# First taps of a depthwise convolution on ScalarE, an earlier x_dbl and evenly spread chunk statistics, in an eight-core Mamba and S6 kernel

## The chip, the cores and the metric

The program runs on the eight cores of one Trainium2 chip. The two images of the batch go to four cores each; all four cores of an image do the whole first layer and the state part of the second, and each then finishes a quarter of the output. The metric is the device time in microseconds (us) of the slowest core. TensorE is called PE in the rows, VectorE DVE, ScalarE ACT, GpSimd POOL and SyncE SP.

## The reference

For x of shape (2, 96, 96, 96), two layers of the same form, x + f(group_norm(x)):

```python
# layer 0
xz = einsum('bchw,ce->bhwe', gn(x), W_in) + b_in;  xx, z = split(xz)
xc = silu(depthwise_conv3x3(xx) + b_dw)                # 192 channels
xl = concat([flat, flat, flipped, flipped])            # 4 x 192 = 768 channels, L = 9216
x_dbl = xl @ W_x                                       # dt_r (6), B (16), C (16)
delta = softplus(dt_r @ W_delta + b_delta)
h_t = exp(delta_t * A) * h_(t-1) + delta_t * u_t * B_t # 768 channels x 16 states
y_t = h_t . C_t + D * u_t
out = (layer_norm(y1 + y2 + y3 + y4) * g + b) * silu(z) @ W_out
# layer 1: one gated scan over four directions, merge, gate, projection
```

## The kernel before

The kernel is written engine by engine; an engine runs its own list of instructions in order and meets the others only at semaphores. Three stages matter here.

**The front (0 to about 155 us).** The projection `xx` of the 64 channels above 128, both image halves, and of the lower half of the first 128 channels is made by TensorE ten and ten bands at a time (`project`) and copied to SBUF by ScalarE (`copy_projection`). VectorE runs the nine taps of the convolution over it, in place, in five pieces (`TAP_PIECES`: 12, 12 and 24 rows of set 0, then 12 and 36 rows of set 1; a row has 96 elements). Tap 0 is a `tensor_scalar`, taps 1 to 8 are `scalar_tensor_tensor`, each waiting for the tap before through `tap_added`. The other half of the first 128 channels goes through TensorE: 12 blocks of four rows (`conv_rows(r)`, r = 0 to 11), each as 27 matmuls on numbers split in a high and a low part. ScalarE makes the high part of a block (`high_rows`), GpSimd makes the low part of blocks 0 and 1, VectorE that of blocks 2 to 11 (`low_rows`), put between its taps by the table `LOW_ROWS_AFTER`, whose keys number the taps 9 * piece + tap. At block 7 (`DELTA_ROWS`) the first chunk's x_dbl and delta are made between the blocks. When the taps are done, VectorE finishes the softplus of chunk 0 (`first_softplus`), times u, in three pairs, and the first dt*u*B (`dbu`).

**The scans.** The 9216 positions are 18 chunks of 512 (`NCH`); a chunk has 16 steps, one for each state (`STEPS`, `g`), and a step has six scans of 128 channels x 512 (`KT`). For each scan ScalarE writes `decay(g, k)` into one of two PSUM banks, so that decay k waits until scan k-2 is done; GpSimd makes dt*u*B in two halves of three (`state`), at most three steps ahead, and after every second step copies the carries (`keep_carry`), for which it waits on the scans of the step before; VectorE scans. TensorE turns the states, ScalarE scales them by C, TensorE adds them. The next chunk's x_dbl (`start_xdbl`, `add_to_xdbl`, `finish_xdbl`) is made four steps ahead; that of chunk 1 falls before step 0. It waits until all six dt of the chunk before are ready, because delta of the chunk before used the same bank; for chunk 1 delta lay in other banks. ScalarE's list before step 0 holds, in this order, `reverse_rest(1)`, `copy_xdbl(1)`, `copy_c(1)`, `decay(0, 0)`, the absolute value of delta(1, 0), `decay(0, 1)`.

**The closing (about 2275 to 2347 us).** 18 units (half a chunk and its mirror) go through a pipeline in turns, written by `turns`: in turn t each engine does its stages for unit t minus the stage's lag. TensorE: `turn_sums` (lag 0), `project_out` (5), `turn_back` (2). ScalarE: `scale_norm` (3), `normalise` (1), `one_over_deviation` (0). GpSimd: `gate` (4). VectorE: `shift` (1, writes the tile `nm` that `normalise` waits for), `token_statistics` (0), `add_residual` (5), `statistics` (5). `statistics` does nothing for an even unit, and for an odd one two `bn_stats` of 96x512 over the two chunks that are now complete. SyncE loads y and z of the next chunk pairs (768 KB each) four pairs ahead at most and stores the two finished chunks in between. Then the group norm of layer 1 needs all of the statistics, and layer 1 follows.

## Time and profile before

| what | us |
|---|---|
| median of 3 runs | 2746.7 (2745.97 to 2759.74) |
| the profiled execution, its own time | 2734.46 |
| its span on the slowest core (core 5) | 2732.6 |
| spans of the eight cores | 2721.9 to 2732.6 (core 7: 2731.5) |
| busy over the span, core 5 | DVE 94%, ACT 86%, PE 83%, POOL 82% |

The profiled execution is one run; its span is the time from the first to the last instruction of one core, and 1.9 us lie around it. Busy shares are means over all stages: in the scans VectorE and GpSimd are both busy nearly throughout, in the front and the closing each engine has its own waits. A row of the timeline gives start, duration and the instruction, with a count where several like it follow one another, and in brackets the idle time ahead of it and what ended it.

### The profile page before, as it was taken

How to read it: one execution, taken by the hardware profiler on the slowest of the kernel's cores; microseconds unless marked ns; L12 is line 12 of the kernel's file. 1: busy time of each engine (PE TensorE's matmuls, PEld its weight loads, DVE VectorE, ACT ScalarE, POOL GpSimd, SP SyncE). 2: the span in 40 equal slices, each digit the busy share in tenths (PEclk: the TensorE clock that was granted, in tenths of full speed). 3: DMA queues.
4: the chain of work that ended last, by engine and by line, in shares of the span. 5: the costliest groups of instructions: out<-in, count | busy, mean ns of one | idle time of the engine just before them, and what ended most of it. 6: DMA issues, size and time to landing. Idle time of an engine off the chain costs nothing. (4 is left out here: it accounts for less than half of the span.)

```text
span 2732.6 us, 43392 instructions; the slowest of 8 cores (2721.9 to 2732.6 us)
## 1 busy us (share of the span) xinstructions
PE 2267.1 (83%) x13640; PEld 1661.2 (61%) x13640; DVE 2575.7 (94%) x2473; ACT 2343.9 (86%) x3905; POOL 2249.5 (82%) x895
## 2 busy tenths in 40 slices
PE   7978888888888888888888888888888667888699
PEld 3656666666666666666666666666666555544488
DVE  7999999999999999999999999999999997799953
ACT  5679999998999999999999999999999888577731
POOL 2069999999999999999999999999999994442230
PEclk9999999999999999999999999999999999997599
DMA  4431211221121111112111120211211325345840
GB/s 118 118 101 44 70 44 55 55 52 51 52 66 36 63 59 44 55 48 74 59 62 59 51 78 32 74 57 49 65 47 57 86 101 179 100 172 187 279 127 12
DMA packets 71610, 214.43 MB, mean 78 GB/s; under 512 B 11532, under 2 KB 16534, under 8 KB 70423
## 3 DMA queue, kind: packets, MB, share of 16 engines
q1 hardware_dynamic: 67012, 198.34, 22.8%
q0 software_dynamic: 3392, 12.98, 1.5%
q8 instruction: 113, 1.85, 0.3%
q14 instruction: 113, 0.93, 0.1%
q10 hardware_dynamic: 980, 0.34, 0.1%
HBM read 135.70 MB, written 75.92 MB: 77 GB/s over the span
## 5 line engine op out<-in xcount | busy, mean ns | idle before, releaser
L844 POOL TENSOR_TENSOR arena<-arena 128x1536 f32<-128x1536 f32 x575 | 1975.3, 3552 | 118.4 <-DVE arena L1389 118.4
L1414 DVE TENSOR_TENSOR_SCAN arena<-banks,carry,arena 128x512 f32<-128x512 f32 x1728 | 2045.7, 1257 | 15.1 <-ACT banks L1093 12.4
L1783 PE MATMUL banks<-cst,arena 128*128 128x128 f32 x10584 | 1351.2, 276 | 355.5 <-DVE arena L1414 169.2
L1783 PEld LDWEIGHTS banks<-cst,arena 128*128 128x128 f32 x10584 | 1169.2, 141 | 774.6 <-DVE arena L1414 571.4
L1093 ACT ACTIVATE banks<-arena,aneg 128x512 f32<-128x512 f32 x1728 | 1195.9, 692 | 109.8 <-DVE arena L1414 105.9
L1105 ACT ACTIVATE arena<-banks,cct 128x384 f32<-128x384 f32 x1152 | 650.8, 565 | 6.2 <-PE banks L1783 5.1
L1778 PE MATMUL banks<-arena,cst 128*128 128x512 f32 x612 | 314.9, 597 | 0.7 <-ACT arena L1016 0.7
L823 POOL TENSOR_TENSOR arena<-arena 128x1024 f32<-128x1024 f32 x51 | 125.6, 2463 | 0.0
L1519 DVE TENSOR_TENSOR_SCAN arena<-arena 128x768 f32<-128x768 f32 x66 | 118.5, 1819 | 3.8 <-ACT arena L1220 1.8
L1709 PE MATMUL banks<-arena,wdl 97*128 97x512 f32 x216 | 111.2, 598 | 1.4 <-ACT arena L1027 0.8
L1924 PE MATMUL banks<-arena 96*128 96x384 f32 x288 | 108.5, 533 | 3.9 <-DVE arena L1499 3.9
L1910 PE MATMUL banks<-arena,cst 128*128 128x480 f32 (+1 forms) x192 | 77.3, 564 | 37.9 <-DVE arena L1519 37.3
L1968 PE MATMUL banks<-y_hi,w 128*128 128x384 f32 x384 | 104.1, 343 | 3.3 <-DVE y_low L1557 2.4
L1257 ACT CAST y_hi<-arena 128x384 fp32r<-128x384 f32 x48 | 24.5, 513 | 86.7 <-DVE arena L1566 70.3
L1778 PEld LDWEIGHTS banks<-arena,cst 128*128 128x128 f32 x612 | 92.9, 192 | 2.6 <-ACT arena L1016 1.5
L1924 PEld LDWEIGHTS banks<-arena 96*128 96x128 f32 x288 | 60.1, 212 | 48.7 <-issue 13.5
L1337 DVE SCALAR_TENSOR_TENSOR arena<-arena,taps 128x1152 f32<-128x1152 f32 (+2 forms) x40 | 87.6, 2190 | 1.1
L905 POOL TENSOR_TENSOR arena<-arena 128x384 f32<-128x384 f32 x24 | 32.4, 1359 | 66.8 <-ACT arena L1206 66.8
L1910 PEld LDWEIGHTS banks<-arena,cst 128*128 128x128 f32 x192 | 40.1, 273 | 75.0 <-issue 73.9
L1220 ACT COPY arena<-arena 128x1536 f32<-128x1536 f32 x24 | 68.3, 2846 | 12.1 <-DVE arena L1519 12.0
L1566 DVE SCALAR_TENSOR_TENSOR arena<-banks,b1s,arena 128x384 f32<-128x384 f32 x48 | 28.7, 612 | 50.0 <-PE banks L1949 39.0
L1968 PEld LDWEIGHTS banks<-y_hi,w 128*128 128x128 f32 x384 | 70.9, 191 | 5.5 <-DVE w L1571 4.1
(184 smaller groups left out, 1814.4 us busy)
## 6 DMA issues: line engine op xcount, KB each, us to landing
arena<-bc_d SPq DMA_DIRECT2D x144, 512.0 KB, 3.9
h_d<-arena SPq DMA_DIRECT2D x96, 384.0 KB, 2.4
y_d<-arena SPq DMA_DIRECT2D x17, 768.0 KB, 6.7
arena<-y_d SPq DMA_DIRECT2D x17, 768.0 KB, 5.9
arena<-u_d SPq DMA_DIRECT2D x35, 256.0 KB, 3.2
z_d<-arena SPq DMA_DIRECT2D x27, 256.0 KB, 3.0
arena<-z_d SPq DMA_DIRECT2D x9, 768.0 KB, 7.8
arena<-u_d SPq DMA_DIRECT2D x34, 128.0 KB, 3.7
```

The source lines that it names most:

```text
L823: pool.tensor_tensor(du[:, m % 2, ks, :], dt[:, m % 2, ks, :], u_of(m, pair), ALU.mult).then_inc(du_ready, 2)
L844: pool.tensor_tensor(dbu[:, g % DBU_RING, ks, :], du[:, c % 2, ks, :], b, ALU.mult).then_inc(dBu_ready, 1)
L1093: act.activation(DA[k % 2][:, :], dt[:, c % 2, k, :], ACT.Exp, scale=aneg[:, n * KT + k:n * KT + k + 1]) \
L1105: act.activation(sc[:, use % SC_RING, :], P[b % 2][:, 0:UC], ACT.Copy, scale=cct[:, c % 3, b, n:n + 1]) \
L1414: dve.tensor_tensor_scan(h[:, g % H_RING, k, :], DA[k % 2][:, :], dbu[:, g % DBU_RING, k, :], carry[:, n, k:k + 1], ALU.mult, ALU.add).the ...
L1519: dve.tensor_tensor_scan(l_h[:, n % HRING, :], a, v, start, ALU.mult, ALU.add).then_inc(l1_scanned, 1)
L1709: pe.matmul(delta_bank(m, i)[:, :], wdl[:, i * 128:(i + 1) * 128], xd[0:97, :], start=True, stop=True) \
L1778: pe.matmul(delta_bank(m, i)[:, :], ident, part[:, i % 2, :], start=False, stop=True, skip_group_check=True) \
L1783: return pe.matmul(to, of, ident, start=first, stop=True, is_transpose=True, skip_group_check=True)
L1910: mm = pe.matmul(to[:, at:at + n_], ident, of, start=True, stop=True)
L1924: pe.matmul(bank[i % 2 * 3 + j][:, 0:R4], l_w[:, w * 128:(w + 1) * 128], xr[:, r * R4:(r + 1) * R4], start=True, stop=True).then_inc(l1_ps ...
L1968: mm = pe.matmul(bank[j][:, 0:TM], w, y, start=(n + i == 0), stop=(n == 2 * NDIR - 1 and i == 2))
```

## The change

- **x_dbl of chunk 1.** `start_xdbl(1)` waits for z and u, no longer for dt of chunk 0. ScalarE's list before step 0 becomes: decay(0,0), decay(0,1), reverse_rest(1), decay(0,2), decay(0,3), copy_xdbl(1), decay(0,4), copy_c(1), decay(0,5), and then the absolute value and the exponential of delta(1, 0).
- **Tap 0 of pieces 1 to 4** is made by ScalarE (`multiply_first_tap`): piece 1 after `copy_projection(6)`, piece 2 in row block 0, piece 3 in row block 2, piece 4 in row block 3. VectorE waits on `first_tap` and does taps 1 to 8 there.
- **The low rows** stand at other taps; those of block 11 come after the first pair of chunk 0's softplus.
- **Closing.** The two `bn_stats` of a chunk pair are made one in each of the two turns that follow, ahead of the residual; the last pair's two come behind the turns.

```diff
-LOW_ROWS_AFTER = {19: 2, 22: 3, 25: 4, 28: 5, 33: 6, 36: 7, 38: 8, 41: 9, 43: 10, 44: 11}
+LOW_ROWS_AFTER = {19: 2, 21: 3, 24: 4, 28: 5, 33: 6, 37: 7, 38: 8, 42: 9, 44: 10}
+FIRST_TAP_AT = {0: 2, 2: 3, 3: 4}
...
+        def taps_until(n):
+            return 9 + 8 * n
...
-                        sp.wait_ge(tap_added, 9 * len(TAP_PIECES))
+                        sp.wait_ge(tap_added, taps_until(len(TAP_PIECES) - 1))
...
+            def multiply_first_tap(n):
+                set_, first, last, projections = TAP_PIECES[n]
+                act.activation(p_ac[set_][:, first:last, :], p_x2[:, set_, first:last, 0:W], ACT.Copy, scale=taps[:, set_, 0:1]) \
+                    .then_inc(first_tap, 1)
...
             for i in range(1, XB):
                 copy_projection(i)
+                if i == TAP_PIECES[1][3]:
+                    act.wait_ge(projection_copied, TAP_PIECES[1][3])
+                    act.wait_ge(taps_in, 16 * BIAS_LOADS)
+                    multiply_first_tap(1)
...
                     for c in z_with(r2 * 2 + q):
                         silu_z(c)
+                    if r2 * 2 + q in FIRST_TAP_AT:
+                        multiply_first_tap(FIRST_TAP_AT[r2 * 2 + q])
...
             act.preload_act_table_set("natural_log_exp_and_others")
+            decay(0, 0)
+            decay(0, 1)
+            reverse_rest(1)
+            decay(0, 2)
+            decay(0, 3)
+            copy_xdbl(1)
+            decay(0, 4)
+            copy_c(1)
+            decay(0, 5)
             for g in STEPS:
...
-                if made := piece(g, XDBL_AT):
+                if (made := piece(g, XDBL_AT)) and made[0] > 1:
                     reverse_rest(made[0])
...
             for n, (set_, first, last, projections) in enumerate(TAP_PIECES):
                 dve.wait_ge(projection_copied, projections)
-                for tap in range(9):
-                    add_tap(set_, tap, first, last - first, 9 * n + tap)
+                wait(dve, first_tap, n)
+                for tap in range(1 if n else 0, 9):
+                    add_tap(set_, tap, first, last - first, taps_until(n) - 9 + tap)
...
             for pair in range(PAIRS):
                 first_softplus(pair)
                 first_times_u(pair)
+                if pair == 0:
+                    low_rows(NR // 2 - 1)
...
+            def chunk_statistics(j, i):
+                chunk = (met[j], NCH - 1 - met[j])[i]
+                dve.wait_ge(x1_ready, 4 * (j + 1))
+                dve.bn_stats(bnst[:, chunk * 6:(chunk + 1) * 6], xr[:, chunk * T:(chunk + 1) * T])
+
             def statistics(u):
-                if u % 2:
-                    dve.wait_ge(x1_ready, 2 * (u + 1))
-                    for chunk in (unit(u)[0], NCH - 1 - unit(u)[0]):
-                        dve.bn_stats(bnst[:, chunk * 6:(chunk + 1) * 6], xr[:, chunk * T:(chunk + 1) * T])
+                if u >= 2:
+                    chunk_statistics(u // 2 - 1, u % 2)
-            turns([(SHIFT, shift), (STATS, token_statistics), (RESIDUAL, add_residual), (RESIDUAL, statistics)])
+            turns([(SHIFT, shift), (STATS, token_statistics), (RESIDUAL, statistics), (RESIDUAL, add_residual)])
+            for i in range(2):
+                chunk_statistics(MID - 1, i)
...
             def start_xdbl(m):
-                wait(pe, dt_ready, KT * m)
                 if m == 1:
                     pe.wait_ge(z_silu, Z_TILES)
+                else:
+                    wait(pe, dt_ready, KT * m)
```

## Rows read from the trace of the kernel before

**Rows 1.** Spans and granted TensorE clock of the cores.
```profile
core 7: 2731.5 us, clock 0.976
```

**Rows 2.** GpSimd's timeline, start of the scans: start us, us, instruction.
```profile
155.00 17.01 POOL L844 TENSOR_TENSOR arena<-arena 128x1536 f32<-128x1536 f32 x5 [118.43 <-DVE arena L1389]
```

**Rows 3.** GpSimd's waits, 155 to 200 us, core 5: total, times, longest.
```profile
POOL carry L830 <- DVE arena L1414: 3.7, 2, 3.4
```

**Rows 4.** The same of core 7.
```profile
POOL carry L830 <- DVE arena L1414: 2.7, 2, 2.4
```

**Rows 5.** GpSimd's timeline at the end of chunk 3: dBu of step 63.
```profile
616.73 6.92 POOL L844 TENSOR_TENSOR arena<-arena 128x1536 f32<-128x1536 f32 x2
```

**Rows 6.** VectorE's timeline there: the first scan of step 63.
```profile
620.34 1.28 DVE L1414 TENSOR_TENSOR_SCAN arena<-banks,carry,arena 128x512 f32<-128x512 f32 x1 [0.32 <-issue]
```

**Rows 7.** TensorE's clock there, core 5: stretch, busy of each engine, PEclk, DMA share.
```profile
621.60:631.80 10.20, 9.59 (x44) 8.70 (x43) 6.78 (x7) 5.46 (x10) 10.20 (x5) 0.50 0.20 53
```

**Rows 8.** VectorE's waits from 619 to 640 us, core 5.
```profile
DVE arena L1414 <- ACT banks L1093: 4.8, 3, 2.3
```

**Rows 9.** The same of core 7.
```profile
DVE arena L1414 <- ACT banks L1093: 1.2, 3, 0.8
```

**Rows 10.** First taps of pieces 1 to 4: group of a line, busy us, mean ns.
```profile
L1334 DVE TENSOR_SCALAR arena<-arena,taps 128x1152 f32<-128x1152 f32 (+2 forms) x4 | 5.1, 1266 | 0.0
```

**Rows 11.** VectorE's timeline in the front.
```profile
99.11 7.66 DVE L1337 SCALAR_TENSOR_TENSOR arena<-arena,taps 128x3456 f32<-128x3456 f32 x2
...
123.36 0.77 DVE L1357 TENSOR_TENSOR x_rows_lo<-arena,x_rows_hi 97x588 fp32r<-97x588 f32 x1 [4.47 <-ACT x_rows_hi L987]
...
132.86 0.77 DVE L1357 TENSOR_TENSOR x_rows_lo<-arena,x_rows_hi 97x588 fp32r<-97x588 f32 x1 [1.15 <-ACT x_rows_hi L987]
...
159.55 1.28 DVE L1414 TENSOR_TENSOR_SCAN arena<-banks,carry,arena 128x512 f32<-128x512 f32 x1 [4.68 <-ACT banks L1093]
```

**Rows 12.** ScalarE's timeline in the front.
```profile
35.37 0.57 ACT L992 COPY arena<-banks 128x490 f32<-128x490 f32 x1 [0.32 <-PE banks L1651]
...
77.85 0.58 ACT L1071 ACTIVATE arena<-banks,vec 128x384 f32<-128x384 f32 x1 [4.21 <-PE banks L1737]
...
100.35 1.26 ACT L982 ACTIVATE arena<-arena,vec 128x1152 f32<-128x1152 f32 x1
...
143.23 3.18 ACT L982 ACTIVATE arena<-arena,vec 128x3456 f32<-128x3456 f32 x1
...
157.37 0.58 ACT L1000 COPY arena<-banks 80x512 f32<-80x512 f32 x1 [7.27 <-PE banks L1690]
...
158.82 0.69 ACT L1093 ACTIVATE banks<-arena,aneg 128x512 f32<-128x512 f32 x1
```

**Rows 13.** TensorE's timeline, core 5: row block 4 and x_dbl of chunk 1.
```profile
80.72 0.41 PE L1737 MATMUL banks<-x_rows_hi,taps 97*128 97x384 f32 x1 [1.10 <-DVE x_rows_lo L1357]
...
151.92 2.00 PE L1681 MATMUL banks<-arena,wx 128*80 128x512 f32 x2 [4.43 <-DVE arena L1373]
```

**Rows 14.** TensorE's timeline, core 7: row block 4.
```profile
83.22 0.42 PE L1737 MATMUL banks<-x_rows_hi,taps 97*128 97x384 f32 x1 [0.72 <-DVE x_rows_lo L1357]
```

**Rows 15.** Who waited for whom in the closing, 2270 to 2350 us.
```profile
ACT arena L1176 <- DVE nm L1438: 5.5, 7, 1.0
```

**Rows 16.** VectorE's timeline in the closing, end of one turn and start of the next.
```profile
2300.97 0.42 DVE L1449 TENSOR_TENSOR arena<-banks,arena 96x256 f32<-96x256 f32 x1 [0.61 <-PE banks L1878]
...
2301.75 1.28 DVE L1457 BATCH_NORM_STATS2 bnst<-arena 96x6 f32<-96x512 f32 x2
2302.96 1.00 DVE L1438 SCALAR_TENSOR_TENSOR nm<-tm,rs 128x4 f32<-128x4 f32 x1
```

**Rows 17.** DMA issues in the closing: KB each, median us to landing.
```profile
arena<-y_d SPq DMA_DIRECT2D x5, 768.0 KB, 6.6
```

**Rows 18.** SyncE's queue: y of pair 6 is asked for.
```profile
2303.70 0.42 SPq L702 DMA_DIRECT2D arena<-y_d  x1
```

**Rows 19.** TensorE's timeline: turn_sums of unit 12, the first of pair 6.
```profile
2313.20 0.88 PE L1783 MATMUL banks<-cst,arena 128*128 128x128 f32 x6 [1.02 <-ACT arena L1176]
```

More of the change, by code:

```diff
@@ L350, in vmamba_then_s6 @@
         tap_added = sem("tap_added")
+        first_tap = sem("first_tap")
         sets_silu = sem("sets_silu")
@@ L977, in silu_part @@
             def silu_part(part):
-                set_, pieces = ((0, ((18, 0, HH // 2), (27, HH // 2, HH))), (1, ((36, LATE, HH),)), (1, ((45, 0, LATE),)))[part]
-                for taps_, first, last in pieces:
-                    act.wait_ge(tap_added, taps_)
+                set_, pieces = ((0, ((1, 0, HH // 2), (2, HH // 2, HH))), (1, ((3, LATE, HH),)), (1, ((4, 0, LATE),)))[part]
+                for n, first, last in pieces:
+                    act.wait_ge(tap_added, taps_until(n))
                     rows = p_ac[set_][:, first:last, :]
@@ L1050, in _ @@
                 copy_projection(i)
+            act.wait_ge(projection_copied, 2 * XB)
             for r2 in range(NR // 4):
@@ L1131, in _ @@
                 for k in range(2, KT):
-                    if is_state(g):
+                    if is_state(g) and g:
                         decay(g, k)
@@ L1139, in _ @@
                         copy_fold(g // N)
-                if is_state(g + 1):
+                if is_state(g + 1) and g + 1:
                     decay(g + 1, 0)
@@ L1143, in _ @@
                     copy_y(done, 0)
-                if made := piece(g, XDBL_AT):
+                if (made := piece(g, XDBL_AT)) and made[0] > 1:
                     reverse_rest(made[0])
-                if made := piece(g - 1, XDBL_AT):
+                if (made := piece(g - 1, XDBL_AT)) and made[0] > 1:
                     copy_xdbl(made[0])
-                if made := piece(g - 1, TURN_C_AT):
+                if (made := piece(g - 1, TURN_C_AT)) and made[0] > 1:
                     copy_c(made[0])
@@ L1153, in _ @@
                     minus_one_plus_exp(*made)
-                if is_state(g + 1):
+                if is_state(g + 1) and g + 1:
                     decay(g + 1, 1)
@@ L1335, in add_tap @@
                 else:
-                    dve.wait_ge(tap_added, earlier)
+                    wait(dve, tap_added, earlier)
                     dve.scalar_tensor_tensor(rows, moved, taps[:, set_, tap:tap + 1], rows, ALU.mult, ALU.add) \
```

## The prediction

> **What bounds the kernel now.** I read the spans of the cores first, because the metric is the slowest of them: core 5 ends at 2732.6 us (the table above) and core 7 only 1.1 us before it [rows 1], so a gain counts only as far as both have it. Then GpSimd's timeline and waits from the start of the scans on. The reader is to see that GpSimd starts its dt*u*B at 155.00 behind VectorE's first one [rows 2], waits for VectorE's scans twice in the first two pairs of steps, 3.7 us in all on core 5 and 2.7 on core 7 [rows 3, 4], and then not again for 450 us. At step 63 its first half of dBu ends at 616.73 + 3.46 = 620.2, and VectorE, idle for 0.32, starts that step's first scan at 620.34 [rows 5, 6]. So over the first four chunks the two are nearly equal in speed, but GpSimd is the slower one: it starts with a lead, uses it up and paces VectorE at the end of chunk 3. What VectorE gains at the start it keeps only as far as GpSimd gets earlier too. Right after, core 5 has TensorE at 0.50, the 1.2 GHz level, for the whole of 10.2 us [rows 7], and VectorE waits 4.8 us for decays, against 1.2 on core 7 [rows 8, 9]. Both engines come out of that place together, with or without the change.
>
> **First taps.** The four `tensor_scalar` of pieces 1 to 4 take 5.1 us of VectorE [rows 10]. They don't all arrive. VectorE reaches the low rows of block 9 and waits 4.47 us until 123.36 for ScalarE's high rows, and waits again, 1.15 us, until 132.86 for block 10 [rows 11]. Both waits hang on ScalarE, which is in the delta work of block 7 and behind it, and that in turn on TensorE's blocks. So 132.86 is an anchor. Before, tap 44 and the low rows of block 11 follow it; in the new order all taps are done ahead of block 10's low rows (the freed 5.1 us buy tap 42 ahead of block 9's, where VectorE still arrives some 5 us early), and block 11's low rows only change places with a pair of softplus. Behind the anchor one tap of 3456 elements is gone: 7.66 / 2 = 3.83 us [rows 11].
>
> ScalarE pays. Tap 0 of 1152 and of 3456 elements I price by its own activations of those sizes, 1.26 and 3.18 us [rows 12], 2304 between them at 2.2: 7.9 us in four. Three lie where ScalarE waits for a block of TensorE. The longest, 3.18, is ahead of a wait of 4.21 [rows 12], so it fits with 1 us over; if it did not, that block's silu would be late by the rest and nothing more, as TensorE works one block ahead. Piece 1's stands among the copies of the projection. The copy after it had 0.32 of idle [rows 12], so copies and, through the two banks, TensorE get late by 1.26 - 0.32 = 0.9. That delay is given back at block 4, where TensorE waited 1.10 us on core 5 and 0.72 on core 7 for low rows [rows 13, 14] that now come some 4 us earlier (two first taps less, and one tap fewer ahead). The anchor thus moves by -0.2 on core 5 and +0.2 on core 7; its bounds are -1.1 (no delay at all) and +0.9 (nothing given back). Gain at VectorE's first dBu, and at GpSimd's start: 4.0 and 3.6 us.
>
> **x_dbl of chunk 1 and the decays.** Before, VectorE has its operands at 154.87 and waits 4.68 us for decay(0, 0) [rows 11]; ScalarE stands behind copy_xdbl(1), idle for 7.27 us since 150.1, because TensorE waited 4.43 us for the last dt and began x_dbl only at 151.92 [rows 12, 13]. Now ScalarE makes decay(0, 0) where reverse_rest(1) stood, at about 149.5, before VectorE needs it at 154.87 - 4.0 = 150.9. TensorE starts x_dbl at about 147.5, when its last block ends, takes the 157.37 - 151.92 = 5.4 us that it took before, and is done by 153, ahead of copy_xdbl, which stands behind decay(0, 3) at about 154. u of chunk 1 is the one other thing it waits for; no wait for that shows in the rows. What is late next is decay(1, 0), now behind the absolute value and exponential of delta: I estimate 0.6 us of VectorE. VectorE's start thus moves by 4.0 + 4.7 = 8.7 on core 5. But GpSimd starts only 4.0 earlier. It loses its 3.7 us of waits, as the scans it waited for are ahead of it now, and gets 7.7 earlier on core 5 and 3.6 + 2.7 = 6.3 on core 7; VectorE's further 1 to 2 us are spent waiting for it before step 63. At both bounds: 3.6 if GpSimd kept all its waits, 8.7 if it paced nothing.
>
> **Closing.** ScalarE's `normalise` waits seven times, 5.5 us in all, for nm [rows 15]. The place is the turn after two `bn_stats`: they take 1.28 us together, push `shift` back by 1.2, and nm, only 128x4 numbers, then takes 1.00 us beside GpSimd's gate [rows 16]. In a turn without statistics VectorE idles 0.61 ahead of the residual, waiting for TensorE [rows 16]; one `bn_stats` every turn, 0.60 apart, is put just there. So nm is made on time in every turn, ScalarE and TensorE run through, and 5.5 us go. Bounds: 5.5, and nothing if nm goes on being late. The last pair's two statistics cost what they cost before, behind the last residual. Is the data there? y of pair 6 is asked for at 2303.70, lands in 6.6 (median) at 2310.3 and is used at 2313.20 [rows 17 to 19], a margin of 2.9; from the store ahead of it to its use the turns get shorter by about 2 x 1.1, so 0.7 remains.
>
> **Sum.** Core 5: 7.7 + 5.5 = 13.2, ending at 2719.4. Core 7: 6.3 + 5.5 = 11.8, ending at 2719.7, now the slowest. So the span falls by 12.9 to 2719.7 and the execution's own time from 2734.5 to 2721.6. The runs' median, 2746.7, is 12.2 above that execution; nothing in one profile explains this, so I carry the difference over: 2746.7 - 12.9 = 2733.8 us. About 0.5%, here 13.7 us, is what a measurement of this kernel can tell from no change; the forecast lies just inside.
>
> **Rivals.**
> - TensorE's low stretch at the end of chunk 3 falls on the core that ends last. Two waits of different length at one place, 4.8 and 1.2 us [rows 8, 9], go with stretches of different length, so it is not the program alone that sets it. If core 7 draws core 5's wait it ends 3.6 later: 12.9 - 3.6 = 9.3, 2737.4 us. For it: it falls on core 5 now. Against: core 7 would have to draw it, or another core near the end. The Trainium skill (TensorE: Matmul & The Clock Gate, Part 1) says that the gate's window runs freely, so that the same kernel sees different slow stretches in different runs; by that rule this case is open in each run anew, and the trace, with two lengths in one execution, agrees.
> - GpSimd does not pace: the whole 8.7 arrives, and with the closing the gain is 14.2: 2732.5 us. Against it stand rows 5 and 6.
> - The closing is held by something else (nm still beside the gate, y a little late): only the front's 7: 2739.7.
> - The change of order gives nothing at the start, for instance because x_dbl waits for u or ScalarE's row 11 comes late: only 3.8 + 5.5 = 9.3: 2737.4.
> - Slower: y arrives late in the shorter turns. From a landing of 6.6 + 0.7 = 7.3 us on each of the loads of pairs 5 to 7 costs its lateness; at twice the median, 13.2, that is 5.9 x 3 = 17.7 and the kernel ends at 2751.5. It is slower than before from a landing of 11.6 on. Against: no wait for a load is in the view of rows 15.
>
> **How the numbers follow.** Forecast 0.50, with a range of its own of 2730 to 2737 (the anchor's bounds, the last 1 to 2 us of VectorE's lead); low stretch 0.13; GpSimd not pacing 0.10; closing held 0.12; nothing at the start 0.09; late loads 0.06. The range goes down to 2727, where the anchor's 0.9, the 1.3 that GpSimd holds back, core 5's 3.6 and a us of scatter in the median come together, and up to 2743, where a held closing meets a low stretch on the last core; it leaves out the late loads and the ends of the others. Faster by over 0.5%, below 2733.0: the second rival's 0.10 and somewhat under half of the forecast's, 0.34 in all. Slower by over 0.5%, above 2760.4, takes loads later still: 0.05. The rest, 0.61, lies within.
>
> **What would show it.** The first scan at about 151 on core 5, GpSimd's first dBu there too, no idle ahead of `keep_carry` in the first steps, a wait of VectorE for GpSimd already in chunk 0 or 1, step 63 at about 612.6; x_dbl done by 153; in the closing no wait of ScalarE for nm and each turn the same. Wrong it would be made by a scan that starts later than 152, GpSimd waiting on after step 3, nm still at 1.00 us, or a wait for y_d ahead of `turn_sums`.

## The result, and the profile after

The changed kernel takes 2736.4 us (median of 22 runs, the fastest 2729.3); the kernel before takes 2745.6 in as many runs on the same chip. The ratio, 0.9965 with a 95% interval of 0.9948 to 0.9982, is taken over the fast runs alone, those in which the cores of neither half of the chip are held up much by a lower clock, so it is not quite the quotient of the two medians: 9.6 us less, 0.35%. The forecast was 12.9 less, 2733.8 us. The profiled execution of the changed kernel has 2735.3 us of its own, where 2721.6 was forecast. In it cores 0 to 3 take some 8 us longer than cores 4 to 7, and in 13 of the 16 runs behind the ratio the slowest of cores 0 to 3 ends 6 to 17 us after the slowest of the others. In the profiled one this comes from the merging stage at the end alone (from the last scan of layer 1 on, 156 to 157 us against 145 to 147), which has no edit in it. Core 0 of the kernel before and core 0 and core 5 of the changed kernel there (busy time of PE, PEld, DVE, ACT, POOL, then PEclk, DMA share, GB/s):

```profile
2600.00:2733.00 133.00, 124.92 (x689) 119.30 (x687) 65.28 (x114) 34.84 (x61) 19.36 (x18) 1.00 0.22 67
```
```profile
2600.00:2733.00 133.00, 129.33 (x647) 123.89 (x645) 56.81 (x99) 30.86 (x54) 11.36 (x12) 0.85 0.19 58
```
```profile
2600.00:2733.00 133.00, 114.34 (x625) 109.64 (x623) 54.02 (x95) 29.39 (x52) 8.11 (x9) 0.97 0.17 52
```

TensorE's granted clock is 0.83 to 0.85 on cores 0 to 3 and 0.97 to 1.00 on cores 4 to 7. In the kernel before it is 0.99 or 1.00 on all eight, and so it is in a kernel below that differs from the changed one only by the place of one instruction (the statistics behind the residual). So it does not come with the edit; why these cores were granted less in this execution is open. The stages are compared one by one below.

The spans of the cores, answering to rows 1:

```profile
core 0: 2733.1 us, clock 0.964
...
core 5: 2720.3 us, clock 0.973
...
core 7: 2720.7 us, clock 0.973
```

Cores 5 and 7, on which the forecast was worked out, end 0.9 and 1.0 us from its 2719.4 and 2719.7. Core 0 sets the end now, by the clock of its last stage.

This table is worked out from the traces, each number the mean over the eight cores, in us from the start. "Product" is GpSimd's first dt*u*B; "closing" runs from the last scan to the aggregation of the group norm.

| | first product | first scan | step 63 | last scan's end | closing |
|---|---|---|---|---|---|
| before | 155.5 | 159.6 | 620.2 | 2264.5 | 80.2 |
| after | 150.8 | 150.8 | 613.8 | 2258.1 | 74.7 |
| difference | -4.7 | -8.8 | -6.4 | -6.4 | -5.5 |

The stages up to the end of the closing thus give 6.4 + 5.5 = 11.9 us, inside the interval of the measured ratio (4.9 to 14.3 us).

**Start of the scans.** GpSimd's timeline and waits on core 5 (start us, us, instruction; the waits: total, times, longest), answering to rows 2 and 3:

```profile
151.73 17.00 POOL L850 TENSOR_TENSOR arena<-arena 128x1536 f32<-128x1536 f32 x5 [114.32 <-DVE arena L1419]
169.63 0.19 POOL L836 COPY carry<-arena 128x12 f32<-128x12 f32 x1 [0.89 <-DVE arena L1444]
...
POOL carry L836 <- DVE arena L1444: 1.2, 2, 0.9
```

VectorE's timeline there, answering to rows 11:

```profile
133.31 0.77 DVE L1384 TENSOR_TENSOR x_rows_lo<-arena,x_rows_hi 97x588 fp32r<-97x588 f32 x1 [1.14 <-ACT x_rows_hi L993]
...
151.71 7.19 DVE L1444 TENSOR_TENSOR_SCAN arena<-banks,carry,arena 128x512 f32<-128x512 f32 x6
160.79 3.63 DVE L1444 TENSOR_TENSOR_SCAN arena<-banks,carry,arena 128x512 f32<-128x512 f32 x3 [1.90 <-ACT banks L1111]
165.08 1.28 DVE L1444 TENSOR_TENSOR_SCAN arena<-banks,carry,arena 128x512 f32<-128x512 f32 x1 [0.66 <-ACT banks L1111]
```

The 4.68 us of rows 11 are gone, the first scan starts with GpSimd's product, on this core 7.8 us earlier than before. But in step 1 VectorE waits 1.90 and 0.66 us for decays, and GpSimd behind it 1.2 us in place of 3.7. ScalarE and then TensorE on core 5, answering to rows 12 and 13, say why:

```profile
158.92 0.60 ACT L1027 ACTIVATE arena<-banks 128x512 f32<-128x512 f32 x1 [1.57 <-PE banks L1746]
159.55 0.63 ACT L1097 ACTIVATE arena<-arena 128x512 f32<-128x512 f32 x1
160.08 0.68 ACT L1111 ACTIVATE banks<-arena,aneg 128x512 f32<-128x512 f32 x1
```
```profile
147.78 1.02 PE L1718 MATMUL banks<-arena,wx 128*80 128x512 f32 x2
...
151.92 1.39 PE L1727 MATMUL banks<-arena,wx 128*80 128x512 f32 x2 [2.27 <-ACT arena L1016]
155.61 0.90 PE L1733 MATMUL banks<-cst,arena 96*128 96x96 f32 x4 [2.29 <-ACT arena L1011]
156.81 2.07 PE L1746 MATMUL banks<-arena,wdl 97*128 97x512 f32 x2 [0.30 <-ACT cct L1023]
```

x_dbl of the second chunk starts at 147.78 at full clock (1.02 us for one f32 matmul, which the profile has as two; 2.00 before [rows 13]), then TensorE waits twice for 2.3 us, and its delta matmul takes 2.07 us. The stretch from 155 to 163 us has a granted clock of 0.51, the 1.2 GHz level. decay(1, 0), at 160.08, stands behind the absolute value and the exponential of that delta.

**End of chunk 3**, GpSimd and VectorE, answering to rows 5 and 6, and VectorE's waits from 613 to 634 us, the same on cores 5 and 7, answering to rows 8 and 9:

```profile
610.91 6.93 POOL L850 TENSOR_TENSOR arena<-arena 128x1536 f32<-128x1536 f32 x2
...
614.52 2.46 DVE L1444 TENSOR_TENSOR_SCAN arena<-banks,carry,arena 128x512 f32<-128x512 f32 x2 [0.26 <-issue]
...
DVE arena L1444 <- ACT banks L1111: 2.1, 2, 1.5
```

The first half of dBu ends at 614.4 and the scan starts right behind: the two engines meet here as before, 5.8 us earlier on this core. The wait of VectorE for GpSimd that the forecast looked for in chunk 0 or 1 is not there: from 200 to 616 us VectorE waits 0.3 us in all on this core, just ahead of this scan.

**First taps**, ScalarE's groups and its timeline at block 4, core 5, answering to rows 10 and 12:

```profile
L1003 ACT ACTIVATE arena<-arena,taps 128x3456 f32<-128x3456 f32 x1 | 3.2, 3182 | 0.0
L1003 ACT ACTIVATE arena<-arena,taps 128x1152 f32<-128x1152 f32 x2 | 2.5, 1256 | 0.0
L1003 ACT ACTIVATE arena<-arena,taps 128x2304 f32<-128x2304 f32 x1 | 2.2, 2212 | 0.0
...
80.58 0.58 ACT L1089 ACTIVATE arena<-banks,vec 128x384 f32<-128x384 f32 x1 [1.13 <-PE banks L1774]
```

7.9 us in four, as forecast, and the longest leaves 1.13 us of the wait that hides it.

**Closing**, core 5: ScalarE's wait, one turn of VectorE, and the y of pair 6 with its first use, answering to rows 15, 16, 18 and 19:

```profile
ACT arena L1203 <- DVE nm L1468: 0.5, 2, 0.2
...
2301.06 0.66 DVE L1486 BATCH_NORM_STATS2 bnst<-arena 96x6 f32<-96x512 f32 x1
2301.75 0.42 DVE L1479 TENSOR_TENSOR arena<-banks,arena 96x256 f32<-96x256 f32 x1
...
2302.68 0.16 DVE L1468 SCALAR_TENSOR_TENSOR nm<-tm,rs 128x4 f32<-128x4 f32 x1 [0.18 <-ACT rs L1195]
...
2300.20 0.45 SPq L708 DMA_DIRECT2D arena<-y_d  x1
...
2307.87 1.60 PE L1820 MATMUL banks<-cst,arena 128*128 128x128 f32 x12
```

nm takes 0.16 us in place of 1.00, ScalarE's 5.5 us of waits are 0.5, and every turn is 3.16 us. y is asked for 7.67 us ahead of its use and lands in 6.3 (median of the five): 1.4 us are left.

### The profile page after: what moved, and what is told of

Its sections match the earlier page's. It is cut to its first block and busy times, and to the rows that moved or that the text cites. A ratio compares the mean times of both kernels' runs of the same rounds, so it can differ in the third digit from the quotient of the medians.

```text
span 2733.1 us, 43397 instructions; the slowest of 8 cores (2706.7 to 2733.1 us)
## 1 busy us (share of the span) xinstructions
PE 2281.1 (83%) x13640; PEld 1676.2 (61%) x13640; DVE 2570.5 (94%) x2469; ACT 2349.6 (86%) x3909; POOL 2249.6 (82%) x895
## 5 line engine op out<-in xcount | busy, mean ns | idle before, releaser
L2005 PE MATMUL banks<-y_hi,w 128*128 128x384 f32 x384 | 112.7, 369 | 2.4 <-DVE y_low L1593 2.4
L1947 PEld LDWEIGHTS banks<-arena,cst 128*128 128x128 f32 x192 | 40.9, 278 | 75.9 <-issue 74.8
L2005 PEld LDWEIGHTS banks<-y_hi,w 128*128 128x128 f32 x384 | 79.1, 214 | 4.4 <-DVE w L1607 3.1
L1247 ACT COPY arena<-arena 128x1536 f32<-128x1536 f32 x24 | 68.3, 2845 | 12.2 <-DVE arena L1555 12.2
```

Source lines behind the costliest of these rows:

```text
L1947: mm = pe.matmul(to[:, at:at + n_], ident, of, start=True, stop=True)
L2005: mm = pe.matmul(bank[j][:, 0:TM], w, y, start=(n + i == 0), stop=(n == 2 * NDIR - 1 and i == 2))
```

## The experiments

Twelve kernels ran, on four chips. Where a kernel is the changed one with an edit, the diff is against it. Where no ratio is given, a kernel ran once or a few times, and only its stages are read, as means over the cores (in brackets the changed kernel's). How far such means can be trusted, one pair shows: the changed kernel and the one below with the statistics behind the residual are the same program up to the closing, and their means differ by 0.7 us at the first product, 0.8 at step 63 and 1.3 at the last scan's end. Counted from the first product they differ by 0.1 at step 63 (463.0 and 462.9) and by 0.6 at the last scan's end (2107.3 and 2106.7).

**The three parts alone.** The first has only the new order of x_dbl and the decays, the second only the first taps and the low rows, the third only the closing.

```
 x1:  start_xdbl(m): if m == 1: no wait for dt_ready; decay(0, 0..5) ahead of the loop
 x2:  FIRST_TAP_AT, multiply_first_tap, the new LOW_ROWS_AFTER
 x3:  chunk_statistics, one a unit, ahead of add_residual
```

> The kernel before with the first part alone: x_dbl of chunk 1 without its wait for dt, and the decays of step 0 ahead of the copies. Theory (GpSimd paces): the first scan of a core starts 4.0 to 5.1 us earlier (before: 157.5 to 161.0), right when VectorE's first dt*u*B ends, GpSimd starts where it did (153.8 to 156.8), loses its waits in the first four steps (2.7 to 3.7 us before), and step 63 starts earlier by just that, 2.4 to 3.7 us, with VectorE waiting for GpSimd's dBu from chunk 0 on. Rival (VectorE paces): step 63 starts 4.7 to 5.1 us earlier, as much as the first scan. Rival (the delta of chunk 1 becomes late): VectorE stalls by 2 us or more at the first scans of step 1, and step 63 starts less than 2 us earlier.

> The kernel before with the second part alone: ScalarE makes tap 0 of four pieces, the low rows moved. Theory (anchor): VectorE's last wait for high rows ends within 0.3 us of where it did, one tap of 3.8 us is gone behind it, and both the first dt*u*B and the first scan come 3.6 to 4.0 us earlier, with the 4.7 us stall ahead of the first scan still there, as x_dbl waits for the last dt, which is earlier too; step 63 then also starts 3.6 to 4.0 us earlier. Rival (all 5.1 us of first taps arrive): 5.1 us everywhere. Rival (ScalarE's taps make TensorE's blocks late): the anchor moves 0.9 us or more and the gain is 2.9 us or less.

> The kernel before with the third part alone: chunk statistics one per unit. Theory: the front and the scans stay as they were, the time from the last scan to the group norm's aggregate falls from 80.2 to 74.5 us, ScalarE's waits for nm (5.5 us, seven times) fall below 0.5 us, nm takes 0.16 us everywhere. Rival (loads of y become late in the shorter turns): VectorE or TensorE shows waits for DMA of y and the stretch is 76 us or more.

Means of the cores, in the columns of the table above:

| | first product | first scan | step 63 | last scan's end | closing |
|---|---|---|---|---|---|
| order alone | 155.6 | 155.6 | 618.8 | 2263.4 | 80.2 |
| taps alone | 150.2 | 152.4 | 613.8 | 2257.8 | 80.2 |
| closing alone | 155.5 | 159.3 | 620.0 | 2263.6 | 74.7 |

The order moves step 63 by 1.4 us only, under the 2.4 to 3.7 expected; the rival of a late delta came true. VectorE stalls 2.7 to 3.6 us in step 1, and GpSimd still waits 1.0 to 1.9 us by core in the second pair of steps.

The taps move the first product by 5.3, of which 1.6 is the anchor (the low rows of block 10 come at 131.77, before at 133.36), and step 63 by 6.4. The expectation of 3.6 to 4.0 everywhere was missed, most at the first scan, which comes 7.3 earlier: VectorE's stall ahead of it is 2.2 us in place of 4.1. TensorE on core 5 of this kernel, answering to rows 13:

```profile
143.69 1.09 PE L1702 MATMUL banks<-arena,wx 128*80 128x512 f32 x2 [0.72 <-DVE arena L1392]
```

The low rows of block 11 come behind the first pair of the softplus here, so TensorE's last block ends nearer to the last dt: it waits 0.72 us for it and not 4.43, and makes x_dbl at full clock, 1.09 us for a matmul in place of 2.00. About half of the stall that the forecast gave to the order thus goes with the taps. In the changed kernel the anchor is 0.6 us later than here and step 63 the same, so the order adds some 0.6 us on top of the taps. The closing is worth its 5.5 wherever it stands.

**The place of the statistics.** The forecast said that one `bn_stats` is put just where VectorE idles ahead of the residual. This kernel has it behind the residual.

```
-            turns([(SHIFT, shift), (STATS, token_statistics), (RESIDUAL, statistics), (RESIDUAL, add_residual)])
+            turns([(SHIFT, shift), (STATS, token_statistics), (RESIDUAL, add_residual), (RESIDUAL, statistics)])
```

> The changed kernel with the one statistics instruction of a turn behind the residual and not ahead of it. Theory (the place counts: the gap ahead of the residual takes it): behind the residual it pushes shift of the next turn back by 0.6 us less the slack of 0.15 us, in every turn, so that some 14 turns take 0.45 us more each and the stretch from last scan to aggregate is 79 to 81 us, with nothing of the gain left. Rival (spreading alone counts, two in a turn being too many): 74.4 us as in the changed kernel.

The closing took 74.8 us, the rival's case. One turn of VectorE in this kernel:

```profile
2302.02 0.42 DVE L1479 TENSOR_TENSOR arena<-banks,arena 96x256 f32<-96x256 f32 x1 [0.40 <-PE banks L1915]
...
2302.69 0.68 DVE L1486 BATCH_NORM_STATS2 bnst<-arena 96x6 f32<-96x512 f32 x1
2303.29 0.14 DVE L1468 SCALAR_TENSOR_TENSOR nm<-tm,rs 128x4 f32<-128x4 f32 x1
```

The idle time ahead of the residual is back, 0.40 us, nm is on time all the same and the turn is again 3.16 us. So the place didn't matter; one a turn did, as a single `bn_stats` fits into the turn at either place and two don't.

**Does GpSimd set the pace?** This kernel leaves out most of dt*u: from the second chunk on GpSimd multiplies 8 of 512 columns.

```
-                pool.tensor_tensor(du[:, m % 2, ks, :], dt[:, m % 2, ks, :], u_of(m, pair), ALU.mult).then_inc(du_ready, 2)
+                pool.tensor_tensor(du[:, m % 2, ks, 0:8], dt[:, m % 2, ks, 0:8], u_of(m, pair)[:, :, 0:8], ALU.mult).then_inc(du_ready, 2)
```

> The changed kernel with GpSimd's products dt*u cut to 8 of their 512 columns from chunk 1 on, so this kernel leaves most of that part of the computation out. Theory 1: GpSimd sets the pace of the scan stage by a hair (its work between two chunk ends 117.0 us, VectorE's 116.75). Then VectorE paces once GpSimd is relieved: step 63 some 1.0 to 1.5 us earlier than in the changed kernel (612.5 against 613.8), the last scan's end 3.5 to 5 us earlier (about 2254 against 2258.1), and VectorE's waits for dBu near the ends of chunks gone. Rival: VectorE and ScalarE pace already, GpSimd's slack is an accident of profile order; the last scan ends within 1 us of 2258. If instead it ends more than 10 us earlier, GpSimd takes VectorE's time through more than its own queue.

Cores 6 and 7 of it began their scans 12 us late in this execution (their first x_dbl started at 113 us), so I read cores 0 to 5. From the first product to the last scan's end they take 2103.4 us, the changed kernel 2107.3; to step 63 they take 462.5 against 463.0. Waits from 200 to 2250 us on core 1, first of the changed kernel, then of this one:

```profile
DVE arena L1444 <- ACT banks L1111: 5.9, 9, 1.5
...
POOL carry L836 <- DVE arena L1444: 2.5, 5, 0.6
```
```profile
DVE arena L1444 <- ACT banks L1111: 1.6, 8, 0.2
...
POOL carry L836 <- DVE arena L1444: 95.6, 140, 1.5
```

Relieved, GpSimd waits for VectorE 95.6 us in all. The whole stage is 3.9 us shorter, within the 3.5 to 5 expected, but that is not the pace alone. VectorE's waits for decays, from the first scan to the last, are 7.3 us in the changed kernel (4.3 to 12.0 by core) and 5.6 here. Less these waits the stage takes 2099.1 to 2100.9 us on the changed kernel's cores and 2097.5 to 2098.0 here: the pace costs some 2.2 us. Up to step 63 it costs 0.5 of the 1.0 to 1.5 us that I expected: there the two are level, and it is the stalls of the first steps, on either engine, that show.

**The fold earlier.** VectorE stalls at the ends of some chunks, where TensorE folds the merge weights.

```
-                    if b == 2 and g % N == FOLD_STEP and folded(g // N):
+                    if b == 0 and g % N == FOLD_STEP and folded(g // N):
```

> The changed kernel with TensorE finishing the fold of the merge weights (chunks 3, 6 and so on) two blocks earlier in its step, ahead of the turned block that it stood behind. Theory 1: GpSimd sets the pace and its own waits at the ends of chunks are what the run pays; VectorE's stall there shrinks by some 1 to 2 us a time but only its lead comes back, so the last scan ends within 1 us of the changed kernel's (2258.1, mean of the cores). Rival: VectorE's stalls at the ends of chunks 3, 6, 9 and 12 reach GpSimd each time, and the last scan ends 3 to 5 us earlier.

Last scan's end 2259.2 (2258.1), from the first product 2109.0 us (2107.3): no gain, and if anything a loss. No core takes less than 2107.4 from the first product; four of the changed kernel's take 2104.9 to 2106.1.

**The order on ScalarE, two tries.** Both put decays of step 1 ahead of the second chunk's first dt.

```
 x8, ScalarE:  decay(1,0)  decay(1,1)  abs  decay(1,2)  exp  scale(0,0)  decay(1,3)  copy  scale(0,1)  decay(1,4)  ln ...
 x10, ScalarE: decay(1,0)  decay(1,1)  abs  exp  copy  ln  decay(1,2)  decay(1,3)  decay(1,4)  scale(0,0)  decay(1,5) ...
 x10, TensorE: the logarithm of (1, 0) is added ahead of turning step 0
```

> The changed kernel with one difference on ScalarE: the four operations of the second chunk's first dt (absolute value, exponential, copy, logarithm) stand behind and between the decays of step 1 and no longer ahead of them. Theory 1: in the changed kernel VectorE stood still in step 1 (1.90 us and 0.66 us on core 5) because decay(1,0) had to wait on ScalarE for the delta matmul of TensorE, which ran at half the clock, and GpSimd's first waits (0.9 to 1.7 us by core) come from that stall. Then the scans of step 1 follow each other without a gap, GpSimd waits under 0.5 us between 150 and 200 us, and step 63 starts about 1.0 us earlier than in the changed kernel (612.8 against 613.8, mean of the cores); the last scan ends at about 2257. Rival: the stall only changes its cause (the first dt of chunk 1 comes late, VectorE waits for it behind scan 3 of step 1), GpSimd waits as before, step 63 at 613.8 plus or minus 0.3.

> A second try at the order on ScalarE, after the first moved the stall (VectorE then waited 3.1 to 4.1 us and 2.1 us in step 1, GpSimd 3.5 to 4.5 us, step 63 at 616.8 against 613.8): decay(1,0) and decay(1,1) stand ahead of the four operations of the second chunk's first dt, decay(1,2) to decay(1,4) ahead of the first block's scaling, and TensorE adds the logarithm ahead of turning that block. Theory 1: the one stall left in the changed kernel was ScalarE's queue, and GpSimd's wait follows VectorE's stall one for one. Then step 1's scans have no gap over 0.5 us, GpSimd waits at most 0.3 us near 168 us in place of 0.9 to 1.7, and from the first GpSimd product to step 63 it takes 461.9 us where the changed kernel takes 463.0 (mean of the cores). Rival: the scan ring or the turning of step 0 holds the stage in its place, with the same sum of stalls: 463.0 plus or minus 0.3.

The first made it worse: step 63 at 616.8 (613.8). VectorE's timeline in step 1, ScalarE's, and GpSimd's waits, core 5:

```profile
151.75 10.76 DVE L1448 TENSOR_TENSOR_SCAN arena<-banks,carry,arena 128x512 f32<-128x512 f32 x9
166.63 1.28 DVE L1448 TENSOR_TENSOR_SCAN arena<-banks,carry,arena 128x512 f32<-128x512 f32 x1 [4.13 <-ACT banks L1111]
170.03 0.69 DVE L1434 SCALAR_TENSOR_TENSOR arena<-arena,banks 128x512 f32<-128x512 f32 x1 [2.12 <-PE banks L1819]
...
165.44 0.58 ACT L1123 ACTIVATE arena<-banks,cct 128x384 f32<-128x384 f32 x1 [3.69 <-issue]
...
POOL carry L836 <- DVE arena L1448: 4.7, 2, 4.5
```

The stall of 1.9 us is gone; nine scans run through. But TensorE adds the exponential to delta before it turns step 0's states, the exponential now comes late, and ScalarE waits 3.69 us for that turning with decay(1, 3) behind it. GpSimd's waits grew by 3.5 us on this core and its step 63 came 3.6 later: what GpSimd waits for here, step 63 pays. The second had step 63 at 613.8, 463.6 us behind the first product against 463.0: no gain, and 0.6 us more, outside the rival's range as well. Its waits, VectorE and GpSimd, core 5:

```profile
DVE arena L1454 <- ACT banks L1111: 3.4, 3, 1.6
...
POOL carry L836 <- DVE arena L1454: 2.0, 1, 2.0
```

GpSimd's first wait shrank to 0 to 0.7 us by core, and one of 1.2 to 2.1 us came in the next pair of steps. The order wasn't what was wrong.

**Three of these together**: the first of the two orders, the fold, the statistics behind the residual.

> The changed kernel with three further edits: the first dt's chain of chunk 1 behind the decays of step 1 (as in the first kernel of this set), the fold earlier (as in the second), and the closing statistics behind the residual. Theory 1, that the three add up: about 1.0 + 0.3 + 0 us under the changed kernel, so the ratio to the kernel before is 0.9955 to 0.9965 (the changed kernel had 0.9965), and the first scan, step 63 and the last scan's end lie at 150.5, 612.8 and 2257. Rival: half of the front's gain is lost again in the scan stage as before, and the ratio is 0.9965 to 0.9975.

The ratio to the kernel before is 0.9979 (0.9938 to 1.002), outside both expectations, step 63 at 617.0, the last scan's end at 2263.6: they don't add up. The order costs 3.0 us up to step 63 in its own kernel, and the fold at least brings none.

**Why the low rows of block 10 move: TensorE's clock.** On core 0 and on core 6 of the changed kernel the stretch from 106 to 112 us reads (busy time of PE, PEld, DVE, ACT, POOL, then PEclk, DMA share, GB/s):

```profile
106.00:112.00 6.00, 5.38 (x6) 1.37 (x6) 5.96 (x2) 1.51 (x4) 0.00 (x0) 0.50 0.91 202
```
```profile
106.00:112.00 6.00, 4.53 (x12) 1.64 (x12) 5.93 (x3) 3.73 (x8) 0.00 (x0) 1.00 0.88 248
```

Both waited 2.6 us for ScalarE ahead of it. On core 0 it is 7.0 us from the first chunk's x_dbl to the first delta matmul, on core 6 4.3 us, and the low rows of block 10 come at 135.59 and 129.81. This kernel fills the wait with four matmuls whose result nobody reads.

```
                         pe.wait_ge(projection_copied, 2 * XB)
+                        for _ in range(4):
+                            pe.matmul(bank[3][:, :], wzs[:, 0:128], xr[:, 0:T], start=True, stop=True)
                         pe.wait_ge(u_reversed, 1)
```

> The changed kernel with four matmuls of 512 columns, whose result nobody reads, in the 2.6 us for which TensorE waits for ScalarE ahead of the first chunk's x_dbl. In all ten kernels profiled so far the low rows of block 10 start 22.3 us plus the time from x_dbl's first matmul to the first delta matmul behind x_dbl's start, and that time has three values: 4.3 us, 5.8 to 6.0 us and 7.0 us. Theory 1: the three values are TensorE's clock (full, part, half), which fell in the wait. Then it is 4.3 to 4.5 us on every core, the low rows of block 10 start 26.6 us after x_dbl, at 131.2 (mean of the cores; changed kernel 132.4), and the first GpSimd product at 149.7 (150.8). Rival: the clock falls all the same (it follows something else than that wait), the time stays spread over 4.3 to 7.0, mean 5.4; and x_dbl starts 0.1 to 0.6 us later for the matmuls ahead of it.

TensorE's timeline on core 5 of this kernel:

```profile
102.30 3.70 PE L1760 MATMUL banks<-arena,wzs 96*128 96x512 f32 x8
105.84 1.02 PE L1718 MATMUL banks<-arena,wx 128*80 128x512 f32 x2
...
110.15 1.98 PE L1746 MATMUL banks<-arena,wdl 97*128 97x512 f32 x4 [0.30 <-ACT cct L1023]
```

4.3 us on all eight cores, and on all sixteen of the two kernels below; in the eleven kernels without the four matmuls 14 of 88 cores have 4.3 or 4.4. The low rows of block 10 come 26.6 us behind x_dbl on every core, at 131.35 (mean; 132.4), and the first product at 149.8 (150.8). So far the theory held. But the fill is longer than the wait: it takes 3.70 us, and x_dbl starts 3.5 us behind the work before it in place of 2.6, more than the 0.1 to 0.6 of the rival. Against the mean of six kernels, the changed one and five of these experiments with the same front (5.8 us from x_dbl to delta, the low rows at 132.06, the first product at 150.5), 1.5 us are won and 0.9 paid, and some 0.7 arrive.

**The sum of it**, once with the second order of ScalarE and once without, each with two more such matmuls ahead of the second chunk's third x_dbl matmul and of its turned C, and with the statistics behind the residual.

> The changed kernel with the edits of the other two of this set, two more such matmuls each ahead of the second chunk's third x_dbl matmul and of its turned C, and the closing statistics behind the residual. Theory 1, all hold: first GpSimd product at 149.7, step 63 at 611.5 (changed kernel 613.8), closing 74.8, last scan's end at 2256; ratio to the kernel before 0.995 to 0.9965, so some 2 us under the changed kernel, which this measurement can hardly tell from it. Rival: the extra matmuls come in the way of TensorE's own work at half the clock and step 63 stays at 613 to 614.

> The kernel with all the edits of the last set, less the new order on ScalarE: the changed kernel, TensorE kept busy in its waits ahead of the two chunks' x_dbl, the statistics behind the residual. Theory 1: the new order gave nothing (its kernel alone took 463.6 us from the first GpSimd product to step 63, the changed kernel 463.0), and what made the summed kernel 14 us faster than before is the change itself and TensorE's clock. Then the first chunk's x_dbl takes 4.3 us to the first delta on every core, the first GpSimd product starts at 149.7, step 63 at 612.3 to 613.0, the last scan ends at 2256.0 to 2256.8, and the ratio to the kernel before is 0.993 to 0.9955. Rival: with the second chunk's delta at full clock but the old order, VectorE's stall in step 1 comes back in full (1.9 us and more), step 63 is at 613.8 and the ratio 0.9955 to 0.997.

| | first product | first scan | step 63 | last scan's end | closing | ratio to before |
|---|---|---|---|---|---|---|
| with the order | 149.7 | 149.6 | 613.1 | 2256.1 | 75.1 | 0.9937 (0.9894 to 0.998) |
| without it | 149.6 | 149.6 | 611.2 | 2256.5 | 75.2 | 0.9942 (0.9921 to 0.9963) |

TensorE, VectorE and GpSimd of the second on core 5, and the granted clock from 152 to 160 us:

```profile
149.00 1.08 PE L1729 MATMUL banks<-arena,wx 128*80 128x512 f32 x2 [0.55 <-ACT arena L1016]
...
153.53 1.12 PE L1750 MATMUL banks<-arena,wdl 97*128 97x512 f32 x2 [0.30 <-ACT cct L1023]
...
148.78 7.19 DVE L1444 TENSOR_TENSOR_SCAN arena<-banks,carry,arena 128x512 f32<-128x512 f32 x6
156.57 4.81 DVE L1444 TENSOR_TENSOR_SCAN arena<-banks,carry,arena 128x512 f32<-128x512 f32 x4 [0.60 <-ACT banks L1111]
...
148.81 17.02 POOL L850 TENSOR_TENSOR arena<-arena 128x1536 f32<-128x1536 f32 x5 [113.67 <-DVE arena L1419]
165.78 0.20 POOL L836 COPY carry<-arena 128x12 f32<-128x12 f32 x1
...
152.00:160.00 8.00, 5.52 (x27) 3.30 (x28) 7.40 (x7) 7.37 (x15) 8.00 (x4) 1.00 0.18 40
```

The delta matmul takes 1.12 us in place of 2.07, VectorE's stall in step 1 is 0.60 in place of 2.56, and GpSimd doesn't wait at all up to step 63, on any core. From the first product to step 63 it is 461.5 us: before 464.7, changed 463.0; the kernel with the first four matmuls alone has 463.0 too, so these 1.5 us come from the fills in the second chunk. My rival (the stall comes back in full with the order of the changed kernel) fell, and so did my own range, which step 63 beat by 1.1 us. With the order, step 63 came where its rival had it (613 to 614) and not at 611.5, while the ratio was better than expected.

Both kernels beat the kernel before: neither interval reaches 1. Against the changed kernel they were not run side by side, and the intervals of the ratios overlap. That they are ahead of it is shown up to step 63 only. From the first product to the last scan's end the kernel without the order takes 2106.8 us, no less than the 2106.7 of the kernel with the statistics behind the residual: its cores 1, 6 and 7 wait 10.4 or 10.5 us for decays, the others 2.9 to 6.0. By step 63 the order on ScalarE costs 2.0 us here; the last scans' ends, 0.4 apart, say nothing any more.

## Why the prediction was right, and where not

- **The number.** The runs' median came out at 2736.4 for 2733.8, but not by the sum. The profiled execution missed its 2721.6 by 13.7 us, because core 0 took 12.5 us more than before in the last stage, at the lower clock of cores 0 to 3, and 4.6 more between the closing and that stage; the forecast had no term for either. The 12.2 us between profile and median, carried over unexplained, happened to cover it, and that is luck: in the changed kernel the gap is 1.2. The lowest of the kernel before's runs fits this: 2738.8 us beside the changed kernel, 2734.0, 2734.0 and 2734.5 on three chips of the experiments. That its runs beside the changed kernel had the same low clock at the end is likely, not shown.
- **First taps.** The anchor at the low rows of block 10 and the one tap of 3.83 us behind it were right: first product 4.7 us earlier in the mean (3.3 on core 5 and 5.0 on core 7, for 4.0 and 3.6), of which the anchor 1.0 (133.36 to 132.36, mean of the cores) and 3.7 behind it. Of the anchor's 1.0 the way through ScalarE and the projection gives 0.2 (x_dbl starts at 104.85 and 104.63; forecast between -0.2 and +0.2), and 0.8 is TensorE's clock between x_dbl and delta (6.2 and 5.4 us, by chance of the execution), which the forecast knew only at the end of chunk 3. Its bounds, -1.1 to +0.9, are too narrow for a core: -3.6 to +1.5.
- **First scan** with GpSimd's first product: 8.8 us earlier in the mean, 7.8 on core 5, for 8.7. But the split was wrong: the forecast gave 4.7 to the order, and the taps alone bring 7.3, as they also keep x_dbl at full clock.
- **"It loses its 3.7 us of waits"**: this step failed in size. GpSimd keeps 1.2 us on core 5 and 1.1 on core 7, so they gained 5.8 and 6.6 at step 63 and not 7.7 and 6.3. The term under it is "decay(1, 0) ... I estimate 0.6 us of VectorE": it measured 1.90 + 0.66. The estimate took the delta matmul at full clock, and it named u as the one other thing that x_dbl waits for. The new order puts `reverse_rest(1)`, which x_dbl's third matmul needs, behind two decays and `copy_xdbl(1)` behind four: TensorE waits for each of them, 2.3 us each time, and delta then ran at 0.51. With TensorE busy in those waits the stall is 0.60 us and all of the forecast waits are gone (3.2 us from the first product to step 63). In the kernel before that half clock lay on x_dbl (2.00 us for a matmul [rows 13]) and was part of VectorE's wait of 4.68.
- **GpSimd paces.** 0.5 us of the time up to the end of chunk 3 hang on it; over the stage some 2.2. What decided was that its waits and VectorE's stalls in the first steps go together.
- **Closing**: 5.5 of 5.5 us, but the reason of the place was wrong, as the kernel with the statistics behind the residual showed. The cause that stands is two `bn_stats` in one turn.
- **Late y**: no wait; 1.4 us of margin where the forecast had 0.7, as the loads landed in 6.3 and the turns took 7.67.
- **The sum.** For cores 5 and 7 it was right within 1.0 us, by parts that offset each other. Core 5 gained 5.8 us up to step 63 (7.7 forecast), 1.8 from there to the last scan's end, 5.8 in the closing and lost 1.1 behind it. Core 7 gained 6.6 (6.3), lost 3.2, gained 5.3 and 2.1. For the stretches behind step 63, the closing apart, the forecast had nothing.
- **The first rival**, TensorE's low stretch at the end of chunk 3 on the core that ends last, did not come: there cores 5 and 7 both waited 2.1 us, not 4.8 and 1.2 [rows 8, 9]. A low clock did set the end, but on cores 0 to 3 and in the last stage. Another one fell on core 0's first x_dbl (7.0 us): its first product came at 154.0, 3.2 behind the mean, but at the end of the closing it was 1.7 behind, ahead of cores 4 and 7. By the Trainium skill (TensorE: Matmul & The Clock Gate, Part 1) the gate looks at how busy TensorE was, in a window that runs free of the program; the trace agrees: the same wait of 2.6 us is followed by 0.50 on core 0 and 1.00 on core 6, and with the wait filled by 1.00 everywhere.

## What to carry to other kernels

An order that takes a wait away from one engine can hand it to another as a lower clock: where TensorE gets idle inside a chain, price the chain at its half clock too, and fill the wait, but no more than the wait, with matmuls that nobody reads if the chain is on the path. Price an edit with the clock that it leaves to the work behind it: here the taps alone took half of the stall that was put down to the order. Before moving work in a queue, ask which engine waits in turn for what is moved back: twice here the stall only changed its place. And where the slowest core counts, look at the spread over the cores of the point that the sum starts from, not at one core's number. A difference between profile and median that nothing explains is not a term to carry over silently: here it happened to cover a stage that the sum left out.

## What the runs showed of the hardware

- The time from x_dbl to delta, the same instructions on eight cores, fell into three groups in 86 of 88 cases: 4.3 to 4.4 us (14) at a granted clock of 1.00, 5.7 to 6.1 (57) at 0.71 to 0.76 and 6.9 to 7.0 (15) at 0.56 to 0.59. The wait ahead was 2.6 us in all of them. With four matmuls in that wait it was 4.3 us at 1.00 in 24 of 24.
- A lone f32 matmul of 512 columns (two records in the profile) took 1.02 to 1.12 us at a granted clock of 1.00, and 2.00 to 2.08 at the half.
- nm, 128x4 numbers on VectorE, took 1.00 us [rows 16] where GpSimd's gate was running, in the kernel before from 2302.67 to 2304.62 us, and 0.16 or 0.14 where the gate started only after it.
- The same merging stage, without an edit, took 156 to 157 us at a granted clock of 0.83 to 0.85 and 145 to 147 us at 0.97 to 1.00, four cores each of one execution.
